# Steps 2, 4, 12 and 14 in place of 1 to 4 for the row mask's four sums in a fused attention tower

## The diff under test

The four calls of `mask` in VectorE's program move from steps 1, 2, 3, 4 of the "keys" group to steps 2, 4, 12, 14. GpSimd's program keeps its order and its calls; its third and fourth quarter wait for VectorE's second and third sum as before. The fourth call also holds two small operations that close the mask (L1262, L1263).

```diff
     EARLY = 24
+    MASK_AT = (2, 4, 12, 14)
     CHOOSE = 13
...
-                if kind == "keys" and 1 <= j < 5:
-                    mask(im + 1, j - 1)
+                if kind == "keys" and j in MASK_AT:
+                    mask(im + 1, MASK_AT.index(j))
```

## What the kernel has to compute

```python
q = src @ Wq.T + bq
k = src @ Wk.T + bk
v = src @ Wv.T + bv
row_mask = (q[:, :, 0] != 0) & (k[:, :, 0] != 0)
mask = row_mask[:, :, None]
...
prob = jax.nn.softmax(scores, axis=-1)
prob = jnp.where(mask, prob, 0.0)
out = jnp.einsum('bij,bjd->bid', prob, v)
return out @ Wo.T + bo
```

## Where the time went without the edit

| what | value |
|---|---|
| time, median of 3 runs | 1732.21 us (1728.57 to 1735.07) |
| the profiled execution's own time | 1729.86 us |
| span of the profile | 1728.1 us |
| TensorE matmul busy | 1498.0 us (87%) |
| VectorE busy | 1202.3 us (70%) |
| ScalarE busy | 697.7 us (40%) |
| GpSimd busy | 502.4 us (29%) |
| mean granted TensorE clock | 0.943 of full speed |

### One profiled run, no edit

How to read it: one execution, slowest core, us unless ns; L and a number is a source line. 1 busy time by engine, 2 the same in 40 slices (tenths; PEclk the granted TensorE clock), 3 DMA queues, 4 the chain that set the end, 5 groups by cost and what they waited for, 6 DMA issues and landing times. The chain is left out here.

```text
span 1728.1 us, 21943 instructions
## 1 busy us (share of the span) xinstructions
PE 1498.0 (87%) x8011; PEld 679.1 (39%) x8011; DVE 1202.3 (70%) x1865; ACT 697.7 (40%) x790; POOL 502.4 (29%) x462
## 2 busy tenths in 40 slices
PE   4569999999999999999999999999999991388771
PEld 2234444444444443444444434444444340134330
DVE  5877788866688777667788876675667613298772
ACT  1124444453444445434444444444444450133330
POOL 4611222001033350010333501016000003477776
PEclk9569999999999999999999999999999995699996
DMA  8100000100000020000000000000000001123220
GB/s 299 49 1 1 1 0 15 37 1 1 25 12 10 10 67 4 1 1 25 8 8 7 15 1 1 1 29 24 1 1 1 1 1 43 58 78 85 70 70 2
DMA packets 26613, 45.90 MB, mean 27 GB/s; under 512 B 13280, under 2 KB 14773, under 8 KB 24972
## 3 DMA queue, kind: packets, MB, share of 16 engines
q1 hardware_dynamic: 17056, 35.71, 6.8%
q0 software_dynamic: 9216, 8.78, 1.7%
q10 hardware_dynamic: 236, 0.01, 0.0%
HBM read 20.87 MB, written 28.61 MB: 29 GB/s over the span
## 5 line engine op out<-in xcount | busy, mean ns | idle before, releaser
L1237 DVE TENSOR_REDUCE mx<-ps_sa 128x2 f32<-128x1024 f32 x512 | 621.9, 1223 | 263.0 <-PE ps_sa L629 246.7
L990 ACT ACTIVATE p<-ps_sa 128x1024 f32<-128x1024 f32 x512 | 523.9, 1023 | 660.6 <-PE ps_sa L811 657.8
L730 PE MATMUL ps_o<-p,xn 128*64 128x512 f32 x2048 | 558.2, 624 | 0.5 <-ACT oT L942 0.3
L503 POOL DMA_INDIRECT slots_x<-xw,put_at x128 | 129.2, 1009 | 514.5 <-DVE put_at L1340 481.5
L803 PE MATMUL ps_sa<-q,xT 64*128 64x512 f32 x1024 | 254.5, 493 | 14.8 <-ACT p L990 13.0
L629 PE MATMUL ps_sa<-xT,q 64*128 64x512 f32 x1024 | 216.4, 419 | 17.5 <-DVE mx L1237 14.6
L803 PEld LDWEIGHTS ps_sa<-q,xT 64*128 64x128 f32 x1024 | 96.3, 185 | 290.8 <-ACT p L990 256.8
L811 PE MATMUL ps_sa<-q,xT 64*128 64x512 f32 x1024 | 207.6, 401 | 0.0
L805 PE MATMUL ps_sa<-q,xT 64*128 64x512 f32 x1024 | 204.9, 396 | 0.0
L578 POOL DMA_INDIRECT out<-p,add_at x160 | 165.3, 1033 | 67.7 <-issue 44.9
L730 PEld LDWEIGHTS ps_o<-p,xn 128*64 128x64 f32 x2048 | 102.1, 135 | 185.6 <-issue 178.0
(11 more groups left out here) (175 smaller groups left out, 1274.3 us busy)
## 6 DMA issues: line engine op xcount, KB each, us to landing
slots_x<-h SPq DMA_DIRECT2D x16, 650.0 KB, 8.0
xm<-slots_x SPq DMA_DIRECT2D x40, 260.0 KB, 2.7
xh<-in_x SPq DMA_DIRECT2D x8, 528.0 KB
xc<-in_x SPq DMA_DIRECT2D x8, 512.0 KB
out<-h SPq DMA_DIRECT2D x4, 1024.0 KB, 4.2
out<-p,add_at POOLq DMA_INDIRECT x160
slots_x<-xw,put_at POOLq DMA_INDIRECT x128, 2.2
xn<-in_L_ffn_w SPq DMA_DIRECT2D x24, 64.0 KB
```

The lines of the kernel that those rows point to most:

```text
L503: pool.indirect_dma_start(slots_x, bass.IndirectOffsetOnAxis(ap=at, axis=0), rows, None, bounds_check=E * CAP - 1, oob_is_err=False).then_ ...
L730: mm = pe.matmul(ps_o[D * i:D * (i + 1), :], xn[:, t // G % 2, 2 * j + i, :], p32[:, j % R32, i * 512:(i + 1) * 512], start=(j == 0), stop ...
L990: act.activation(p32[:, j % R32, :], ps_s[:, 2 * (j % SB):2 * (j % SB) + 2, :], ACT.Exp, scale=SCALE).then_inc(p_ready, 1)
L1237: dve.tensor_reduce(mx[:, a % QT, 2 * (a // QT):2 * (a // QT) + 2], a_pair(base + p), AX.X, ALU.max).then_inc(a_used, 2)
```

## Expected

The prediction took TensorE to bound the groups: 1732.2 us before, less 13.8 for three keys-group stalls, plus 2.4 for row-maximum waits, gives 1720.8 us, range 1715.5 to 1727.5.

## Timing with the edit

New time over old: 0.9898, so faster.

The changed kernel takes 1715.08 us (median of 6 runs, 1711.87 to 1718.74); the kernel before takes 1732.83 us (6 runs, 1728.57 to 1735.07). The ratio is 0.9898, with a 95% interval of 0.9882 to 0.9913: 15.1 to 20.4 us less. The profiled execution took 1713.15 us.

What follows compares the result with a forecast made beforehand.

Steps and rivals of the forecast that it cites:

- TensorE loses 3.0 us a group because VectorE's sums wait for GpSimd: Keys group, step 5: maxima and logits come late behind the waiting sums; TensorE works 3.46 of 6.48 us, losing 3.02.
- With sums at steps 2 and 4 VectorE finds the products written: Keys group: GpSimd gets two steps, over 4 us, per pair of products, so the 1.56 us wait goes.
- The late sums cost 0.8 us of waiting for the row maximum, 2.4 us in three groups: Keys group, steps 12 and 14: 0.3 us delay plus 1.77 us against 1.25 us slack; TensorE waits about 0.8 us.
- Behind the stall the clock costs 1.58 us, so a stall costs 4.6 us a group and 13.8 in all: Keys groups of three images: 3.02 us lost plus 1.58 at reduced clock, 4.6 us a group, 13.8 us saved.
- the clock term: Stretch after the keys group's stall: granted clock 0.54, taking 3.71 instead of 2.13 us, 1.58 us more.

## Looking back

### Why the prediction was right on the cause and wrong on the size

The measured cause: GpSimd wrote the mask's products into one tile, so the second, third and fourth of VectorE's four sums at steps 1 to 4 each waited about 1.6 us for GpSimd, which had waited for the sum before; the row maxima and the router's logits, which VectorE works out behind the sums, came late, and TensorE, which needs the PSUM banks that they hold, stalled about 3 us at step 5 of the three keys groups (those that work out the next image's mask). The stall and the half clock that went with it, less a wait of 0.8 us a group that the sums at steps 12 and 14 brought, made up 17.1 of the 17.75 us. With two tiles for the products, and the sums left at steps 1 to 4, no sum waited, no keys group stalled, and the kernel took 1713.28 us against 1715.08 of the change and 1732.83 before.

- *TensorE loses 3.0 us a group because VectorE's sums wait for GpSimd.* Right. In place of 3.46 us of matmul in 6.48 us, step 5 holds 3.13 in 3.13.
- *With sums at steps 2 and 4 VectorE finds the products written.* Right for those two, but not needed: with the sums at 1, 2, 12 and 14 the kernel took 1715.71 us, as the change. The prediction didn't say which pair mattered; it is the late one that left steps 3 and 4. The sum at step 14 did wait for GpSimd, 0.34 us.
- *The late sums cost 0.8 us of waiting for the row maximum, 2.4 us in three groups.* Right: 0.84 us in the first group, and TensorE's total wait for row maxima rose by 2.6 us. With the mask left out from image 2 on, a pair of keys and logits group was 0.9 us shorter than after the change.
- *Behind the stall the clock costs 1.58 us, so a stall costs 4.6 us a group and 13.8 in all.* This step failed: the clock term was mis-sized. It was read from one stretch of one group. Over six traces (both kernels, the old steps again, the new steps in some images only, and the late pair alone moved) nine keys groups stalled, and nine with sums at steps 12 and 14 didn't; with the group behind, which holds the router's last logits, the stalled ones took 86.15 us on average (85.61 to 87.40), the others 80.44 (80.42 to 80.48). The difference is 5.7 us where the prediction had 3.8 after the row maximum's 0.8 is taken off; three of it make 17.1 us, near the 17.75 measured. With 0.84 put back, a stall cost 6.5 us. Its pause was 3.0 us in seven of the nine and 1.8 in the other two, so 3.5 us or more lie beyond the pause, not 1.58.

Two things made that term larger. In five of the nine stalled groups the clock fell inside step 5, and that step and the next took about 7.3 and 3.9 us, not 6.48 and 3.71; on average the nine took 45.94 us, 0.7 more than the 45.2 of the trace that the prediction read. And more than 40 us later the logits group behind often ran part of its steps at half clock: in 7 of the 9 behind stalled groups, in none of the 9 behind unstalled groups with late sums. That is 1.0 us on average (40.21 against 39.25 us), a term that the prediction left out. The two make up 1.7 of the 1.9 us by which 5.7 exceeds 3.8. The trace before showed that stretch three times, 1.1 to 1.5 us each over the 39.25 us of a logits group without it, and the prediction did not read it. It should not have put it all down to the stall either: with two tiles, where no group stalled, two of three logits groups had it, and with the mask left out none of three. That the stall brings it on is a strong association here, not shown.

The half clock in two root groups of the trace before (the groups ahead of a keys group), 3.1 us of the difference between the two traces, is not shown to be part of the effect. With the old steps again, and with the sums at 1, 2, 12 and 14, it stood in image 1's root group, ahead of any group that the change touches, and in no other.

The Trainium skill, "TensorE: Matmul & The Clock Gate", section "HAM oscillation — how this bites in real kernels", describes a kernel in which every wait for a DMA leaves the matmuls behind it starting at half clock, so that this cost is paid once for each wait. By that a stall costs its pause and a slow stretch behind it. The traces agree, though TensorE waits for VectorE here, in two pauses of 1.0 to 1.1 and 0.8 to 2.0 us: all nine stalls are followed by a clock near 0.50 of full speed, the lower level of 1.2 GHz, or cut into by it, for about 3.4 to 10 us, and no keys group without a stall has one.

### What to carry to other kernels

When two engines hand one tile back and forth, count the round trip and not the work: four 1.2 us sums fitted into their steps once the products had two tiles, and stalled the third engine with one. A small pause of TensorE should be priced from several instances, with the clock of the groups behind it, as the slow stretch varied from run to run and was worth as much as the pause. Before a fix is credited, try its parts: half of this one did nothing that could be measured.

### What the runs showed of the hardware

The half-clock stretches vary between executions of one instruction order, and within one. With the sums at steps 1 to 4, the keys groups took 45.2 us each in one trace and 45.23, 46.66 and 46.62 in another, and the slow root groups were those of images 2 and 3 in one and that of image 1 in the other. A pause of 1.4 us in the logits group was followed by a clock of 0.76 in one kernel and 1.00 in the other, so the length of the pause alone doesn't say whether the clock falls. Over the eight traces TensorE paused 1.43 to 1.46 us at this point of all 24 logits groups, and a half clock followed in nine. What else decides it was not settled. By contrast the nine unstalled keys and logits pairs with late sums agree within 0.06 us.
